# Attention and merged FFN on eight cores: ten weight slots, the first FFN group inside the last attention chunk, four more weight blocks loaded during the gate

### Which function is being tuned?

```python
xn = _layernorm(x)                                   # x: (4, 4096, 1024)
# attention
q, k = rms_norm(xn @ wq, q_norm_w), rms_norm(xn @ wk, k_norm_w)   # over all 1024 columns
p = softmax(q @ k.T / sqrt(128) + alibi_bias + window_mask)       # 8 heads, window 16
attn = (p @ (xn @ wv)) @ wo
# FFN with merged weights, F = 4096, E = 8
g   = (relu(xn @ gate_w1.T + gate_b1) @ gate_w2.T + gate_b2).mean(axis=1)   # (B, E), over all tokens
mW1 = W1 + einsum('be,efh->bfh', g, TW1);  mb1 = b1 + g @ Tb1
mW2 = W2 + einsum('be,ehf->bhf', g, TW2);  mb2 = b2 + g @ Tb2
out = x + attn + gelu(xn @ mW1.T + mb1) @ mW2.T + mb2
```

### Which lines change?

- Four more weight blocks are loaded ahead of the gate's end, into four regions of `Z` (`extra`) that are free once the gate weights have been cast; the ring of four goes on behind them.
- There are ten slots for merged FFN1 weights, not nine, and eight merges per chunk, not seven. The room comes from the squares (six shared buffers of two heads, `sqs`, for two full ones) and from V (three buffers, not four).
- The RMS normalisation of Q and of K on VectorE is one `tensor_tensor` with a broadcast operand each, not eight `scalar_tensor_tensor`. The product of both norm weights is now applied to K alone, as the scale of ScalarE's copies out of PSUM, of which there are two per pair of heads for K, not one.
- VectorE's order within a chunk is another.
- The last iteration (scores, softmax and P·V of the last chunk) is written out, with the eight matmul units of the first FFN1 group, and their GELUs, between its steps; the bias merges move ahead of it.
- The loads of `yd` and `wo` at the end of FFN1 wait for the same point of the work as before, counted anew.

```diff
-SLOTS = 9
-PER_IT = 7
+SLOTS = 10
+PER_IT = 8
+PLACE = (2, 3, 4, 5, 6, 7, 0, 1, 8, 9)
...
-    sqq = take(NQ).rearrange("p (h t) -> p h t", t=QW)
-    sqk = take(NK).rearrange("p (h t) -> p h t", t=QW + WIN)
+    sqs = [take(2 * (QW + WIN)).rearrange("p (h t) -> p h t", t=QW + WIN) for _ in range(6)]
     rbq = take(2 * QW).bitcast(F32)
     rbk = take(2 * (QW + WIN)).bitcast(F32)
     qT = [take(NQ).rearrange("p (h t) -> p h t", t=QW) for _ in range(2)]
     kT = [take(NK).rearrange("p (h t) -> p h t", t=QW + WIN) for _ in range(2)]
-    vB = [[take(1024) for _ in range(2)] for _ in range(2)]
+    vB = [take(1024) for _ in range(3)]
     pB = [take(8 * BK).rearrange("p (h k) -> p h k", k=BK) for _ in range(2)]
...
+    assert o <= 102 * KB
+    m1 = [zb(102 + 4 * PLACE[s], 2048) for s in range(SLOTS)]
     m1v = [m.rearrange("p (k f) -> p k f", f=256) for m in m1]
     u = zb(0, 65536).rearrange("p (f t) -> p f t", t=OWN)
-    m2 = [m1[8], m1[7]]
+    m2 = [m1[8], m1[9]]
...
+    extra = [zf(134, 2048), zf(126, 2048), zf(102, 2048), zf(118, 2048)]
+
+    def place(k):
+        return k if k < 20 else k - 4
     def slot(k):
-        return ring[:, (k % 4) * 2048:(k % 4 + 1) * 2048]
+        if 20 <= k < 24:
+            return extra[k - 20]
+        return ring[:, (place(k) % 4) * 2048:(place(k) % 4 + 1) * 2048]
     def landed(k):
-        return d_ring[k % 4], 16 * (k // 4 + (1 if k % 4 else 0))
+        if 20 <= k < 24:
+            return d_ex[k - 20], 16
+        p = place(k)
+        return d_ring[p % 4], 16 * (p // 4 + (1 if p % 4 else 0))
...
-        for k in range(16, NITEM):
-            j = k - 4 - 16
-            if j < 0:
-                sync.wait_ge(v_xn, 2 * (k - 4) + 2)
-            else:
-                sync.wait_ge(v_mg, merged(j))
+        for k in range(16, 20):
+            sync.wait_ge(v_xn, 2 * (k - 4) + 2)
+            sync.dma_start(out=slot(k), in_=ap["ws"][k - 16]).then_inc(d_ring[k % 4], 16)
+        sync.wait_ge(a_gc, 8)
+        for k in range(20, 24):
+            sync.dma_start(out=slot(k), in_=ap["ws"][k - 16]).then_inc(d_ex[k - 20], 16)
+        for k in range(24, NITEM):
+            sync.wait_ge(v_mg, merged((k - 8 if k < 28 else k - 4) - 16))
...
-        gpsimd.wait_ge(t_f1, 128)
+        gpsimd.wait_ge(t_f1, 120)
...
+    for n in range(5):
+        UN[("F", n)] = len(UN)
+    for hf in range(2):
+        UN[("Y", NCH - 1, 0, hf)] = len(UN)
+    for n in range(5, 8):
+        UN[("F", n)] = len(UN)
+    for hf in range(2):
+        UN[("Y", NCH - 1, 1, hf)] = len(UN)
...
                 tensor.wait_ge(a_rb, n)
             for h in range(8):
-                mm = tensor.matmul(ssp[:, 0:N], onesbf, sq[:, h, 0:N], start=(h == 0), stop=(h == 7))
+                sq = sqs[(8 * i + 4 * which + h // 2) % 6]
+                mm = tensor.matmul(ssp[:, 0:N], onesbf, sq[:, h % 2, 0:N], start=(h == 0), stop=(h == 7))
...
-        for i in range(NCH + 1):
+        for i in range(NCH):
...
-        tensor.wait_ge(a_pt, 2 * NCH)
-        tensor.wait_ge(a_rb, 2 * NCH)
-        for g in range(16):
-            tensor.wait_ge(v_mg, 8 * g + 8)
-            for ft in range(2):
-                for tb in range(4):
-                    n = 8 * g + 4 * ft + tb
-                    if 4 <= n < 8:
-                        tensor.wait_ge(a_un, NUN - 7 + n)
-                    if n >= 8:
-                        tensor.wait_ge(a_gl, n - 7)
-                    for kt in range(8):
-                        mm = tensor.matmul(bank[(n + 4) % 8],
-                                           m1v[g % SLOTS][:, kt, ft * 128:(ft + 1) * 128],
-                                           xnT3[:, kt, WIN + tb * 512:WIN + (tb + 1) * 512],
-                                           start=(kt == 0), stop=(kt == 7))
-                    mm.then_inc(t_f1, 1)
+        def ffn1(n, ps):
+            g, ft, tb = n // 8, (n // 4) % 2, n % 4
+            for kt in range(8):
+                mm = tensor.matmul(ps, m1v[g % SLOTS][:, kt, ft * 128:(ft + 1) * 128],
+                                   xnT3[:, kt, WIN + tb * 512:WIN + (tb + 1) * 512],
+                                   start=(kt == 0), stop=(kt == 7))
+            return mm
+
+        last = NCH - 1
+        scores(last, 0)
+        tensor.wait_ge(v_mg, 8)
+        for n in (0, 1):
+            ffn1(n, unit(("F", n))).then_inc(t_un, 1)
+        scores(last, 1)
+        for n in (2, 3):
+            ffn1(n, unit(("F", n))).then_inc(t_un, 1)
+        ptrans(last, 0)
+        ffn1(4, unit(("F", 4))).then_inc(t_un, 1)
+        pv(last, 0, 0)
+        pv(last, 0, 1)
+        ffn1(5, unit(("F", 5))).then_inc(t_un, 1)
+        ptrans(last, 1)
+        for n in (6, 7):
+            ffn1(n, unit(("F", n))).then_inc(t_un, 1)
+        pv(last, 1, 0)
+        pv(last, 1, 1)
+
+        tensor.wait_ge(a_ex, 4 * NCH)
+        for n in range(8, 128):
+            if n % 8 == 0:
+                tensor.wait_ge(v_mg, n + 8)
+            if n == 10:
+                tensor.wait_ge(a_pt, 2 * NCH)
+            if n == 11:
+                tensor.wait_ge(a_rb, 2 * NCH)
+            if n == 12:
+                tensor.wait_ge(a_un, NUN)
+            if n >= 16:
+                tensor.wait_ge(a_gl, n - 15)
+            ffn1(n, bank[(n + 4) % 8]).then_inc(t_f1, 1)
...
-            if e == 7 and SLOTS <= g < 16:
-                vector.wait_ge(t_f1, 8 * (g - SLOTS) + 8)
+            if e == 7 and g == SLOTS:
+                vector.wait_ge(t_un, UN[("F", 7)] + 1)
+            if e == 7 and SLOTS < g < 16:
+                vector.wait_ge(t_f1, 8 * (g - SLOTS))
             if e == 7 and 16 <= g < 18:
-                vector.wait_ge(t_f1, 8 * (24 - g) + 8)
+                vector.wait_ge(t_f1, 8 * (g - 8))
...
+        vector.tensor_tensor(qkw, qwc, kwc, op=ALU.mult).then_inc(v_w, 1)
...
         def norm(i, which):
             N = chunk(i)[1] + (WIN if which else 0)
-            raw, w, rb, dst, done = ((rawk, kwc, rbk, kT[i % 2], v_k) if which
-                                     else (rawq, qwc, rbq, qT[i % 2], v_q))
+            raw, rb, dst, done = ((rawk, rbk, kT[i % 2], v_k) if which
+                                  else (rawq, rbq, qT[i % 2], v_q))
             vector.wait_ge(a_rb, 2 * i + which + 1)
-            for h in range(8):
-                ins = vector.scalar_tensor_tensor(dst[:, h, 0:N], raw[:, h, 0:N], w[:, h:h + 1],
-                                                  rb[:, 0:N], op0=ALU.mult, op1=ALU.mult)
-            ins.then_inc(done, 1)
+            vector.tensor_tensor(dst[:, :, 0:N], raw[:, :, 0:N],
+                                 rb[:, 0:N].unsqueeze(1).to_broadcast([128, 8, N]),
+                                 op=ALU.mult).then_inc(done, 1)
 
         for i in range(NCH + 1):
             m = PER_IT * i
+            if i == NCH:
+                for e in range(E):
+                    if e:
+                        vector.wait_ge(v_mb, 2 * e - 1)
+                    vector.scalar_tensor_tensor(mb1, Tb1c[:, 32 * e:32 * e + 32], gbc[:, e:e + 1],
+                                                mb1, op0=ALU.mult, op1=ALU.add).then_inc(v_mb, 1)
+                    if e:
+                        vector.wait_ge(v_mb, 2 * e)
+                    vector.scalar_tensor_tensor(mb2, Tb2c[:, 8 * e:8 * e + 8], gbc[:, e:e + 1],
+                                                mb2, op0=ALU.mult, op1=ALU.add).then_inc(v_mb, 1)
             if i:
                 rowmax(i - 1, 0)
             merge(m)
-            if i:
+            merge(m + 1)
+            merge(m + 2)
+            if i:
+                rowmax(i - 1, 1)
                 normalise(i - 1, 0)
-            merge(m + 1)
-            if i:
-                rowmax(i - 1, 1)
-            merge(m + 2)
-            if i < NCH:
-                norm(i, 0)
-            if i:
-                normalise(i - 1, 1)
             merge(m + 3)
             merge(m + 4)
             if i < NCH:
+                norm(i, 0)
+            if i:
+                normalise(i - 1, 1)
+            merge(m + 5)
+            if i < NCH:
                 norm(i, 1)
-            merge(m + 5)
             merge(m + 6)
-
-        for e in range(E):
-            if e:
-                vector.wait_ge(v_mb, 2 * e - 1)
-            vector.scalar_tensor_tensor(mb1, Tb1c[:, 32 * e:32 * e + 32], gbc[:, e:e + 1],
-                                        mb1, op0=ALU.mult, op1=ALU.add).then_inc(v_mb, 1)
-            if e:
-                vector.wait_ge(v_mb, 2 * e)
-            vector.scalar_tensor_tensor(mb2, Tb2c[:, 8 * e:8 * e + 8], gbc[:, e:e + 1],
-                                        mb2, op0=ALU.mult, op1=ALU.add).then_inc(v_mb, 1)
+            if i < NCH:
+                merge(m + 7)
...
-        for m in range(PER_IT * (NCH + 1), 264):
+        for m in range(PER_IT * (NCH + 1) - 1, 264):
...
-            raw, sq = (rawk, sqk) if which else (rawq, sqq)
+            raw = rawk if which else rawq
```

(101 more changed lines are left out.)

### What did one profiled run look like?

How to read it: one execution, slowest core, us unless ns; L and a number is a source line. 1 busy time by engine, 2 the same in 40 slices (tenths; PEclk the granted TensorE clock), 3 DMA queues, 4 the chain that set the end, 5 groups by cost and what they waited for, 6 DMA issues and landing times.

```text
span 1190.8 us, 15251 instructions; the slowest of 8 cores (1174.8 to 1190.8 us)
## 1 busy us (share of the span) xinstructions
PE 919.6 (77%) x5362; PEld 508.5 (43%) x5362; DVE 800.5 (67%) x689; ACT 373.9 (31%) x955; POOL 15.3 (1%) x26
## 2 busy tenths in 40 slices
PE   4899997888888867999999956756737383757567
PEld 2455486676776743444444422322213131323222
DVE  4836088999988998666666636656565566656574
ACT  5666546666666663434433300000000000000000
POOL 0000000000000000000000000000000000000000
PEclk9999999999999997999999978887858697878878
DMA  9898369989998999999999999999999999999995
GB/s 300 265 203 222 102 202 313 301 262 310 302 297 297 301 310 322 329 333 339 332 343 329 334 331 329 333 324 314 326 331 319 336 316 334 327 316 337 312 291 214
DMA packets 54938, 358.43 MB, mean 301 GB/s; under 512 B 6512, under 2 KB 6672, under 8 KB 16592
## 3 DMA queue, kind: packets, MB, share of 16 engines
q1 hardware_dynamic: 46512, 324.03, 82.0%
q0 software_dynamic: 2992, 16.78, 6.4%
q10 hardware_dynamic: 5360, 16.65, 4.2%
HBM read 353.25 MB, written 12.58 MB: 307 GB/s over the span
## 4 chain that ended last, share of the span: by engine, by line
DMA 54%; DVE 23%; PE 12%; issue 7%; ACT 3%; SPq 1%; DVEq 0%; ACTq 0%
DMA ring_s<-ws 50%; DVE acc_s L485 14%; PE bank L282 8%; DVE Z_s L580 4%; DVE Z_s L485 2%; ACT Z_s L741 2%; DMA ring_s<-x 2%; DMA ring_s<-wl 2%; PE bank L304 2%; PE bank L257 1%; PE bank L458 1%; DVE nmax_s L559 1%; SPq L195 0%; DVE lnst_s L499 0%; DVE Z_s L625 0%
## 5 line engine op out<-in xcount | busy, mean ns | idle before, releaser
L485 DVE SCALAR_TENSOR_TENSOR acc_s<-ring_s,gbc_s,acc_s 128x2048 f32<-128x2048 f32 (+1 forms) x198 | 452.4, 2285 | 165.4 <-DMA ring_s<-ws 155.0
L438 PE MATMUL bank<-Z_s 128*128 128x512 bf16 x992 | 248.1, 417 | 172.6 <-DVE Z_s L485 171.6
L438 PEld LDWEIGHTS bank<-Z_s 128*128 128x128 bf16 x992 | 103.4, 105 | 317.1 <-issue 221.7
L422 PE MATMUL bank<-xnT_s,Z_s 128*128 128x512 bf16 x1024 | 222.9, 381 | 0.0
L422 PEld LDWEIGHTS bank<-xnT_s,Z_s 128*128 128x128 bf16 x1024 | 100.6, 98 | 121.9 <-issue 2.2
L485 DVE SCALAR_TENSOR_TENSOR acc_s<-ring_s,gbc_s 128x2048 f32<-128x2048 f32 (+1 forms) x33 | 75.4, 2286 | 98.4 <-DMA ring_s<-ws 95.0
L304 PE MATMUL bank<-xnT_s,Z_s 128*128 128x208 bf16 (+3 forms) x1280 | 126.7, 261 | 1.2 <-ACT Z_s L720 1.1
L803 ACT ACTIVATE Z_s<-bank,cf_s 128x512 bf16<-128x512 f32 x128 | 87.0, 689 | 122.7 <-PE bank L422 122.7
L304 PEld LDWEIGHTS bank<-xnT_s,Z_s 128*128 128x128 bf16 x1280 | 120.2, 101 | 3.2 <-issue 1.9
L485 DVE SCALAR_TENSOR_TENSOR Z_s<-ring_s,gbc_s,acc_s 128x2048 bf16<-128x2048 f32 (+1 forms) x33 | 75.3, 2283 | 13.6 <-DMA ring_s<-ws 10.4
L741 ACT ACTIVATE Z_s<-bank,nmax_s 104x120 bf16<-104x120 f32 (+1 forms) x160 | 55.0, 369 | 78.4 <-DVE nmax_s L559 78.4
(11 more groups left out here) (66 smaller groups left out, 530.8 us busy)
## 6 DMA issues: line engine op xcount, KB each, us to landing
ring_s<-ws SPq DMA_DIRECT2D x279, 1024.0 KB, 10.2
ring_s<-x SPq DMA_DIRECT2D x15, 1024.0 KB, 13.4
ring_s<-wl SPq DMA_DIRECT2D x18, 512.0 KB, 6.1
Z_s<-gw SPq DMA_DIRECT2D x8, 512.0 KB, 15.3
xnT_s<-yd POOLq DMA_DIRECT2D x1, 4096.0 KB, 23.0
yd<-Z_s POOLq DMA_DIRECT2D x9, 416.0 KB, 7.1
cb_s<-xoT ACTq DMA_DIRECT2D x7, 512.0 KB, 15.4
Z_s<-xoT ACTq DMA_DIRECT2D x7, 512.0 KB, 10.8
```

What stands on the lines that cost most here:

```text
L422: mm = tensor.matmul(bank[(n + 4) % 8], m1v[g % SLOTS][:, kt, ft * 128:(ft + 1) * 128], xnT3[:, kt, WIN + tb * 512:WIN + (tb + 1) * 512], ...
L438: mm = tensor.matmul(ps, m2v[k % 2][:, ft, :], u[:, 16 * half + ft, tb * 512:(tb + 1) * 512], start=(half == 0 and ft == 0), stop=(half == ...
L485: vector.scalar_tensor_tensor(dst, slot(k)[:, w], gbc[:, e:e + 1], slot(k - 1)[:, w] if e == 0 else acc[:, w], op0=ALU.mult, op1=ALU.add). ...
```

### How fast was the old version?

| what | value |
|---|---|
| median of 3 runs | 1192.67 us (1192.61 to 1194.68) |
| profiled execution, its own time | 1192.7 us |
| profiled execution, span of the slowest core | 1190.8 us (cores: 1174.8 to 1190.8) |
| busy in the span | PE 919.6 us, DVE 800.5 us, ACT 373.9 us |
| moved by DMA | 358.43 MB, mean 301 GB/s |
| chain that ended last | DMA 54%, DVE 23%, PE 12% |
| longest idle of DVE | L485 waits for ring_s<-ws, 155.0 + 95.0 + 10.4 us |
| longest idle of PE | L438 waits for DVE Z_s L485, 171.6 us |

### What happened to the run time?

New time over old: 0.9839, so faster.

The kernel after the change took 1177.42 us as a median (1173.65 to 1203.46), the kernel before 1192.67 us (1191.58 to 1211.61). The ratio is 0.9839, with a 95% interval of 0.9809 to 0.9869: the change saves 16 to 23 us.

A forecast was written before the change was run, and what follows sets the result against it. It took the DMA queues as the limit from about 440 us to the end. Early blocks (12.5 us) plus less idle DMA in attention (16 us) gave 28 us, so 1166 us, range 1156 to 1180 us.

The forecast's parts named there:

- four weight blocks loaded before the gate ends: In 110 to 150 us, DMA share 0.48: four blocks of 1.05 MB fit there, worth 12.5 us at 336 GB/s.
- DMA kept busier in the attention chunks: Over 300 us of attention, DMA idle falls from some 27 us to some 10 us, worth 16 us.
- The prediction's first statement: From about 440 us to the end DMA queues limit, share 0.99; savings must be bytes no longer outstanding.
- The chunk: 29.5 us predicted: Attention chunk: nine blocks and the store need some 29.5 us at 333 GB/s, with eight merges carried.
- VectorE's durations: Per chunk: an eighth merge adds 2.35 us, normalisation falls from 5.8 to 4.0 us, VectorE needs about 27.3 us.
- FFN1's start: FFN1 ends about 14 us earlier, as a group of it fills 11 us of PE idle in 440 to 454 us.
- An earlier start on PE: A faster FFN1 start on PE gives nothing by itself, because FFN2 waits for merged weights anyway.
- The slower kernel: Broadcast multiply costs twice the estimate, ScalarE's copies delay scores: chunk 33 us, time 1200 us; chance of slower 0.03.

### Why was the prediction right or wrong?

The prediction said 1166 us, by a sum of 28 us: 12.5 for four weight blocks loaded before the gate ends, 16 for DMA kept busier in the attention chunks. The time was 1177.42 us, and the ratio puts the gain at 19 us (16 to 23). That is inside the range of 1156 to 1180 us, but near its edge, and it is the width of the range that holds it: one of the two terms came, the other did not.

**The main cause of the gain: less VectorE time per chunk, so that DMA stays busy during attention.** The prediction's first statement, that the kernel is limited by the bytes still outstanding, held: by 1130 us the kernel after had moved 5.5 MB more, 17 us' worth. Before, VectorE metered the blocks in the chunks and DMA was busy only 0.908 of the time between 180 and 450 us; after, it was 0.986 (means of eight cores). That is 5.4 MB more, 16 us at 327 GB/s; the prediction had 16 us. The match is partly luck: idle DMA time in these 270 us fell by 21 us, not by the 17 us that the prediction's figures give (27 down to 10), and the rate while busy fell from 331 to 325 GB/s, which took 5 us back. With the fused normalisation put into the kernel before, and nothing else, the share was 0.966 and the ratio 0.9875, 15 us. With the whole change but each normalisation still in eight instructions, one per head, the ratio was 0.9928, 9 us, and the share 0.952: the rest of the change, taken together, moves something too. The two do not add up, as they fill the same idle time: 25 us before, 9 us after the first, 13 us after the second, 4 us after the whole change. With seven merges per chunk instead of eight, all else as changed, one execution took 1174.30 us with a share of 0.980.

**The step that failed: four early blocks, 12.5 us.** The prediction took 4.2 MB loaded in the gate's idle time for 4.2 MB fewer outstanding at the end. They were loaded (share 0.446 to 0.736 in 110 to 150 us), but the ring behind them still has four buffers. The merges that read the early blocks free no ring buffer, and DMA idled after the gate (share 0.688 down to 0.486 in 150 to 180 us), giving 1.9 MB back at once. The early blocks alone, put into the kernel before, gave a ratio of 1.0001 (0.9957 to 1.0045): of 4.0 MB loaded early, 2.5 MB were given back by 180 us and 1.2 MB in the chunks, and VectorE's first group of merges ended when it had before. The changed kernel without them took 1176.53 and 1177.32 us, and had moved 0.9 MB less by 1130 us than with them, or 2.7 us, less than the times can tell. This term was worth nothing that could be measured, and its 12.5 us are more than the 9 us by which the sum exceeds the gain.

**The chunk: 29.5 us predicted, 31.0 us measured.** VectorE's durations were right: 1.89 and 2.02 us for the two normalisations, where 4.0 us were predicted in all. The rate was not. The estimate used 333 GB/s, but with the share at 0.986 the cores moved 320.8 GB/s in the chunks, while 335 GB/s were reached in 450 to 680 us. What lowers the rate in the chunks was not tested. The Trainium skill, "HBM Reference", section "Specifications (TRN2)", gives about 358 GB/s per core when both cores of a pair stream; the means of the cores over each stretch here lie below that, at 336 GB/s at most. In the run with the first FFN1 group behind attention two cores read 359 GB/s for 20 us, while two others read 197 and 213 GB/s.

**FFN1's start was misjudged twice.** It was to end 14 us earlier, as its first group now runs inside the last chunk. Its last matmul ended at 687 us where it had been 681 us, since the chunks had become 1.6 us longer each, more than the interleaving saved. No loss is seen from that: by 680 us DMA had moved 7.4 MB more than before. An earlier start on PE was also said to give nothing by itself. With the first group moved behind attention the kernel was 11 us slower (0.9930 against 0.9839): VectorE waited 13.6 us for the first of ten full slots, which only that FFN1 group frees, and on one core DMA's share fell to 0.75 for 40 us. The interleaving is what lets eight merges per chunk go on without a stop.

**The slower kernel** that the prediction feared wanted a chunk of 33 us from a broadcast multiply of twice the cost. The multiply cost what was estimated, and a chunk of 32.7 us, which the normalisation by head produced, was still 9 us faster than the kernel before, as it carried eight merges.

**What stays open.** Between 680 and 1130 us the kernel after moved 323.1 GB/s against 327.2 before, 1.9 MB less, or 5.7 us. The other kernels read 324 to 327 GB/s there with the same code in that stage, and one profile of each kernel does not tell whether the change has a part in it.

### What carries over to other kernels?

When DMA is the limit and one engine frees its buffers, look for the stretches in which that engine's order, not the queue, meters the transfers; time taken off that engine there is worth DMA time, until DMA is full, and a second remedy for the same stretch adds little. Ask of a load ahead of a stage whether the consumer gets ahead by it too: here, with a ring of the same depth and a consumer that merged no sooner, the extra buffers only moved the hole. When a producer is given more slots and more work ahead, check what frees the first slot, and bring that consumer forward too.

### What did the runs show of the hardware?

One float32 `tensor_tensor` with a broadcast operand over 1664 elements took 1.89 us, where eight `scalar_tensor_tensor` over 208 took 2.86 us. Per element that is 1.14 ns, against 1.15 ns for a merge of 2048 elements, so the broadcast shows no price of its own. At a DMA share of 0.99 the rate was not one number: 321 GB/s in the chunks, 335 in FFN1 and 323 to 327 in FFN2, so a share near 1 does not say what rate a stretch can reach.
